# Delta recurrence: the order of the two inner axes (sequence and head element) in its tensors

**Profiler page.** The page is one execution under the profiler, slowest core; times in us unless marked ns, Lnnn a source line. Parts: engine busy times, 40 slices in busy tenths (PEclk is TensorE's granted clock), DMA queues, the critical chain, the costliest instruction groups (busy, mean ns, idle before and its releaser), DMA issues. The chain is left out here.

```text
span 1499.1 us, 24331 instructions
## 1 busy us (share of the span) xinstructions
PE 1234.9 (82%) x7003; PEld 880.0 (59%) x7003; DVE 1104.0 (74%) x2827; ACT 880.6 (59%) x1493; POOL 118.4 (8%) x253
## 2 busy tenths in 40 slices
PE   3888888888874899999999969979999999614675
PEld 2555555555563677877777753457777776412554
DVE  6666666666559677777777773869988888696997
ACT  3555555555443789988898874666666666012332
POOL 0101010101003000000000000000000000002462
PEclk9999999999955899999999987989999999856798
DMA  5000000000000111111111100000000000000000
GB/s 181 2 1 0 0 0 0 0 0 0 1 1 0 46 48 44 46 45 42 42 49 42 48 9 1 1 1 1 1 0 0 0 0 0 11 5 1 14 14 28
DMA packets 21852, 27.12 MB, mean 18 GB/s; under 512 B 1665, under 2 KB 11378, under 8 KB 21810
## 3 DMA queue, kind: packets, MB, share of 16 engines
q1 hardware_dynamic: 21810, 26.61, 5.9%
HBM read 24.37 MB, written 2.23 MB: 18 GB/s over the span
## 5 line engine op out<-in xcount | busy, mean ns | idle before, releaser
L1075 DVE TENSOR_TENSOR ffn_hl<-ffnw_w1n,ffn_hh 128x512 fp32r<-128x512 f32 x256 | 172.0, 690 | 96.0 <-ACT ffn_hh L1057 90.7
L601 ACT ACTIVATE att_prob<-bank 128x384 f32<-128x384 f32 x256 | 111.6, 488 | 169.2 <-PE bank L427 169.2
L1051 ACT ACTIVATE ffnw_w1n<-bank,ffn_b1T 128x512 f32<-128x512 f32 x256 | 176.1, 688 | 28.1 <-PE bank L1017 17.0
L1492 ACT ACTIVATE delta_kwq<-bank 128x512 f32<-128x512 f32 x192 | 182.4, 1154 | 13.9 <-PE bank L1435 13.9
L676 DVE TENSOR_REDUCE att_mx<-bank 128x3 f32<-128x384 f32 x256 | 130.2, 552 | 70.7 <-PE bank L413 70.7
L1057 ACT ACTIVATE ffn_hh<-ffnw_w1n 128x512 fp32r<-128x512 f32 x256 | 162.0, 633 | 8.0
L1445 PE MATMUL bank<-delta_mkq,const 128*128 128x256 f32 x256 | 120.9, 640 | 5.4 <-DVE delta_corr L1523 5.4
L1435 PE MATMUL bank<-delta_kq,delta_sel 128*128 (+1 forms) x512 | 116.2, 381 | 0.0
L1015 PE MATMUL bank<-ffn_xh,ffn_w1h 128*128 (+1 forms) x256 | 102.0, 398 | 2.3 <-DVE ffnw_w2n L1116 2.3
L1435 PEld LDWEIGHTS bank<-delta_kq,delta_sel 128*128 128x128 f32 x512 | 96.2, 190 | 12.5
L1025 PE MATMUL bank<-ffn_hh,ffn_w2h 128*128 128x512 f32 x256 | 101.2, 395 | 0.7 <-DVE ffn_hl L1075 0.7
(11 more groups left out here) (235 smaller groups left out, 2637.4 us busy)
## 6 DMA issues: line engine op xcount, KB each, us to landing
ffnw_w2n<-gates SPq DMA_DIRECT2D x64, 256.0 KB, 3.2
x<-in_L_attn_x SPq DMA_DIRECT2D x4, 512.0 KB, 6.1
ffnw_w2n<-in_L_ffn_w SPq DMA_DIRECT2D x1, 2048.0 KB
out_x<-x SPq DMA_DIRECT2D x8, 256.0 KB, 2.2
const<-in_const SPq DMA_DIRECT2D x1, 400.0 KB
fp_wdn<-in_L_ffn_w_down SPq DMA_DIRECT2D x1, 176.0 KB, 2.4
gates<-ffn_gT SPq DMA_DIRECT2D x8, 16.0 KB
fp_wgn<-in_L_ffn_w_gate SPq DMA_DIRECT2D x2, 64.0 KB, 1.9
```

The source lines that it names most:

```text
L601: act.activation(prob[:, g % 2, r, :], bank[A_BANK + r][:, 0:3 * P], ACT.Exp).then_inc(p_ready, 1)
L1051: act.activation(hid[:, n % 4, :], bank[n % 4][:, :], ACT.Gelu_apprx_tanh, bias=b1T[:, n:n + 1]).then_inc(hid_ready, 1)
L1075: dve.tensor_tensor(hl[:, n % 4, :], hid[:, n % 4, :], hh[:, n % 4, :].bitcast(F32), ALU.subtract).then_inc(hl_ready, 1)
L1492: act.activation(to[:, :, e:e + 2].rearrange("p n e -> p e n"), bank[RING[m % EARLY]][:, :].rearrange("p (e n) -> p e n", e=2), ACT.Identi ...
```

**Starting point.**

| | before |
|---|---|
| time, median of 3 runs | 1500.93 us (1500.18 to 1501.7) |
| the profiled execution's own time | 1500.85 us |
| its span | 1499.1 us |
| TensorE matmul (PE) busy | 1234.9 us (82%) |
| TensorE weight load (PEld) busy | 880.0 us (59%) |
| VectorE (DVE) busy | 1104.0 us (74%) |
| ScalarE (ACT) busy | 880.6 us (59%) |
| GpSimd (POOL) busy | 118.4 us (8%) |
| granted TensorE clock, mean | 0.92 |

**Reference program.**

```python
def out_step(M, xs):
    qt, kt, vt = xs
    yt = jnp.einsum('bhnde,bhne->bhnd', M, qt)
    Mk = jnp.einsum('bhnde,bhne->bhnd', M, kt)
    kouter = kt[..., None, :]
    M = M - alpha * (Mk[..., None] * kouter) + beta * (vt[..., None] * kouter)
    return (M, yt)
```

**Change tried.** In kwq, mkq, state, outer, pair and near the axes (b, e) are swapped to (e, b), and every access is rewritten to match; no instruction is added or removed. VectorE's halves of eight sequences become runs of eight elements; the sum over e reads its input at a stride of 16 elements, where it was contiguous; TensorE's sum and ScalarE's evictions go over 16 neighbours, where they had a stride of eight elements.

```diff
-            kwq = sbt("kwq", [P, 2, 3, SUB, NS, B, DH])
-            mkq = sbt("mkq", [P, 2, (NS + 1) * SUB, B, DH])
+            kwq = sbt("kwq", [P, 2, 3, SUB, NS, DH, B])
+            mkq = sbt("mkq", [P, 2, (NS + 1) * SUB, DH, B])
-            state = sbt("state", [P, 2, B, DH])
+            state = sbt("state", [P, 2, DH, B])
-            outer = sbt("outer", [P, 2, SUB, HB, DH])
-            pair = sbt("pair", [P, 2, 2, HB, DH])
-            near = sbt("near", [P, 2, HB, DH])
+            outer = sbt("outer", [P, 2, SUB, DH, HB])
+            pair = sbt("pair", [P, 2, 2, DH, HB])
+            near = sbt("near", [P, 2, DH, HB])
...
-                        rows = mkq[:, par, 0:NS * SUB].rearrange("p (n t) b e -> p e t n b", n=NS)
+                        rows = mkq[:, par, 0:NS * SUB].rearrange("p (n t) e b -> p e t n b", n=NS)
...
-                            to = kwq[:, k, PLACE[m // 4]].rearrange("p t n b e -> p (t n b) e")
+                            to = kwq[:, k, PLACE[m // 4]].rearrange("p t n e b -> p e (t n) b")
                             e = 2 * (m % 4)
-                            act.activation(to[:, :, e:e + 2].rearrange("p n e -> p e n"),
-                                           bank[RING[m % EARLY]][:, :].rearrange("p (e n) -> p e n", e=2),
+                            act.activation(to[:, e:e + 2],
+                                           bank[RING[m % EARLY]][:, :].rearrange("p (e m b) -> p e m b", e=2, b=B),
                                            ACT.Identity).then_inc(spread_in, 1)
...
-                                    now = state[:, k % 2, bs, :]
+                                    now = state[:, k % 2, :, bs]
...
                                         ins = dve.tensor_tensor(
-                                            mkq[:, par, k * SUB:(k + 2) * SUB, bs, :],
-                                            now.unsqueeze(1).broadcast_to((P, 2 * SUB, HB, DH)),
-                                            kwq[:, par, XQ:XW + 1, :, k, bs, :].rearrange("p x t b e -> p (x t) b e"),
+                                            mkq[:, par, k * SUB:(k + 2) * SUB, :, bs],
+                                            now.unsqueeze(1).broadcast_to((P, 2 * SUB, DH, HB)),
+                                            kwq[:, par, XQ:XW + 1, :, k, :, bs].rearrange("p x t e b -> p (x t) e b"),
                                             ALU.mult)
                                     elif op == 1:
                                         ins = dve.tensor_reduce(dot[:, part],
-                                                                mkq[:, par, (k + 1) * SUB:(k + 2) * SUB, bs, :], AX.X,
+                                                                mkq[:, par, (k + 1) * SUB:(k + 2) * SUB, :, bs]
+                                                                .rearrange("p t e b -> p t b e"), AX.X,
                                                                 ALU.add)
...
                                         ins = dve.tensor_tensor(
-                                            outer[:, part], kwq[:, par, XK, :, k, bs, :],
-                                            u.unsqueeze(3).broadcast_to((P, SUB, HB, DH)), ALU.mult)
+                                            outer[:, part], kwq[:, par, XK, :, k, :, bs],
+                                            u.unsqueeze(2).broadcast_to((P, SUB, DH, HB)), ALU.mult)
```

More of the change, by code:

```diff
@@ L1539, in steps @@
                                     bs = slice(part * HB, (part + 1) * HB)
-                                    now = state[:, k % 2, bs, :]
+                                    now = state[:, k % 2, :, bs]
                                     u = ub[:, par, :, k, bs]
-                                    nxt = state[:, (k + 1) % 2, bs, :]
+                                    nxt = state[:, (k + 1) % 2, :, bs]
                                     if ready[part] is not None:
```

**Effect.** The kernel now needs 0.52% less time.

The change made the kernel 0.5% faster: 1494.94 us, median of 19 runs, against 1501.7 us for the kernel before in the same rounds, ratio 0.9948 (95% interval 0.9937 to 0.9959). The medians differ by 6.8 us, a fifth of the 36 us that the sum in the prediction gave. The profiled execution took 1494.77 us, 6.1 us less than the one before.

What follows compares the result with a forecast made beforehand. The prediction took TensorE to bound the delta recurrence, then VectorE; 30.8 us of VectorE's idle time, 3.9 us of the last sum and about 1 us at first fills gave 36 us off: 1467 us, 8 in 10 between 1459 and 1493.

Steps and rivals of the forecast that it cites:

- TensorE bounded the recurrence, and its strided sum cost double: Delta recurrence: TensorE busy 270.00 of 270 us; the y sum's 16 records, 7.54 us, should get 3.9 us shorter per block.
- VectorE becomes the bound: Delta recurrence: with TensorE needing 14.6 us per block, VectorE sets the pace, 16.4 us per block instead of 18.51.
- VectorE's instructions keep their lengths: VectorE in the recurrence: the condition for the 36 us gain, with the reduction staying at 414 ns, 128 times.
- the other case, a longer reduction: VectorE's reduction, reading every sixteenth element, pays for the stride: in full 30 us, given 15%; a part, another 20%.
- the sum of gains: Recurrence: 30.8 us of VectorE's idle time, 3.9 us at the last sum, about 1 us at first fills: 36 us.
- the first fills: First fills of the recurrence: a gain of about 1 us.
- the case of the full price: VectorE's reduction pays ScalarE's 0.9 ns per element, 233 ns x 128 = 30 us, ending near 1495 us; chance 15%.
- VectorE's idle time, 30.8 us: Delta recurrence: all of VectorE's idle time, 270 - 239.2 = 30.8 us, comes off once VectorE is the bound.
- The last, exposed sum: End of the recurrence: the last y sum, 7.75 us long, gets half as long, a gain of 3.9 us.
- Shorter evictions only feed VectorE earlier: ScalarE's evictions in the recurrence, 1154 ns, get shorter, but ScalarE has idle time, so this only feeds VectorE earlier.
- The strongest way to slower: VectorE: reduction pays in full and the 128 products pay a quarter per element, 15 us more: about 1510 us; slower 0.06.

**Why the prediction was wrong.**

The cause of the outcome: the new order makes TensorE's sums over e up to half as long, which takes some 27 us off, and makes VectorE's reduction read every sixteenth element, which puts some 20 us back. The prediction had summed up 36 us of gain, to 1467 us with its doubts, and took VectorE's instructions to keep their lengths; that step failed (3). The recurrence, from its first spread matmul to the start of the last store of y, took 304.67 us in the kernel before. With TensorE's sum alone reading 16 neighbours the recurrence was 26.9 us shorter than before; with the whole change it was 7.2 us shorter; with the whole change and only the reduction put back to adjacent elements it was 27.6 us shorter, and the kernel took 1475.1 us instead of 1494.94 us. In steps that is -26.9 us for the sum, -0.7 us for all else that the layout changes, the evictions among it, and +20.4 us for the reduction: -7.2 us. The steps are differences of successive kernels, so they add up by themselves; what checks them is that the reductions' own added time, 20.6 us (3), agrees with the 20.4 us. Each length is that of one profiled execution.

1. **TensorE bounded the recurrence, and its strided sum cost double: right.** In the kernel before TensorE was busy for 270 of 270 us. The forecast was that the 16 records of a sum (two for each of eight matmuls) would fall from 7.54 to about 3.6 us. At full clock they take 3.72 us. That eight of the 16 sums would take 5.1 to 5.4 us at a lowered clock was not foreseen, but only the last of them, which nothing hides, showed in the time (6).

2. **VectorE becomes the bound: right.** It is busy for 262 of 270 us, where it was busy for 239, and TensorE now waits for it before every sum but the first.

3. **VectorE's instructions keep their lengths: wrong, and this is the step that failed.** The likeliest case assumed it; the other case, a longer reduction, was given 15% in full and 20% in part. With the whole change the reduction grew from 414 to 575 ns. Eight reductions per block make 8 x 161 = 1.29 us, and the 16 blocks 20.6 us, against 20.35 us found by putting back this one read. The trace of before had shown two engines, TensorE reading and ScalarE writing at a stride of 32 bytes, that took about twice as long (7.54 against 3.62 us for 16 records) and 1.7 times as long (1154 against 688 ns) as contiguous ones; to leave VectorE out of that as the likeliest case had no row behind it. When the kernel before was made to reduce over every eighth element, with nothing else changed, the reduction took 606 ns, so it is the order of the read and no neighbour that costs.
4. **The price of that case was too high, and the sum of gains as well; the two errors nearly cancelled.** ScalarE's 0.9 ns per element had been carried over (233 ns per reduction, 30 us); VectorE paid 161/256 = 0.63 ns. And the gains without it were put at 36 us and, with the reduction put back, were 27.6 us: 24.3 us between the first and the last correction, 2.1 us at the last sum and 1.1 us at the first fills, where the forecast had 30.8, 3.9 and 1 us. That is why 1495 us, named for the case of the full price, is the time that came: the mechanism of that case was right, the hit on the number is luck. Nor did the chances follow from that case: it was given 15%, and it ends only 0.4% under the kernel before, but a time that stays about the same had a chance of only 0.05.

5. **The term that was mis-sized: VectorE's idle time, 30.8 us.** All of it was counted as gain. A block's sum on TensorE waits for VectorE's correction, one short product. From the first block's correction to the last one's the kernel before took 1284.23 - 1014.96 = 269.27 us; with the reduction put back in the new kernel it took 1258.25 - 1013.30 = 244.95 us: 24.3 us less. The two stretches (us, PE, PEld, DVE, ACT and POOL busy, PEclk, DMA share, GB/s), the kernel before first:

```profile
1014.96:1284.23 269.27, 264.57 (x990) 186.74 (x988) 238.46 (x886) 168.87 (x183) 0.00 (x0) 1.00 0.00 0
...
1013.30:1258.25 244.95, 216.04 (x995) 186.87 (x993) 238.26 (x885) 102.26 (x183) 0.00 (x0) 0.96 0.00 0
```

VectorE is as busy in both, and its idle time fell from 30.8 to 6.7 us, not to nothing. What is left is no wait for TensorE: 2.4 us are six pauses of 0.4 to 0.5 us, one in every second block, where the loop over pairs of blocks turns. The profile lays them to ScalarE's evictions, but at the first, before 1064.50 us, the last eviction of that block had ended at 1056.45 us. The rest are gaps that the profile lays to no wait. So VectorE's own pace is 16.3 us in one block and 16.7 us in the next, near the 16.4 us of the forecast. Nor did TensorE hold up every block: the first three steps from correction to correction took 48.42 us in both kernels, and the whole gain lies in the other twelve, which fell from 18.40 to 16.38 us on average.

6. **The last, exposed sum: half right.** The last block's sum has no later work of VectorE to hide behind, and half of its 7.75 us, 3.9 us, was counted as gain. From the last correction to the last store it is 9.25 us before and 6.87 us after, 2.4 us less instead of 3.9. TensorE has now waited 10.9 us for that correction, its granted clock in the stretch is 0.71, and the 16 records take 5.37 us instead of 3.72 us.

The row that shows the clock, a stretch of the kernel after around that last sum (us, PE, PEld, DVE, ACT and POOL busy, PEclk, DMA share, GB/s):

```profile
1281.00:1287.00 6.00, 5.88 (x22) 5.03 (x22) 0.06 (x1) 0.00 (x0) 0.00 (x0) 0.71 0.01 3
```

7. **Shorter evictions only feed VectorE earlier: right.** With ScalarE's evictions alone changed in the kernel before they fell from 1154 to 597 ns, and the time stayed (ratio 0.9996, 0.9979 to 1.0012). The first correction came 24.82 us after the first spread matmul, 1.3 us sooner than before; about 1 us had been forecast.

8. **The strongest way to slower: did not come.** It had VectorE's products with the state pay for their new order as well, to some 1510 us. The products with operands in runs of eight took 686 ns, as before (688).

**What to carry to other kernels.**

A change of layout moves the stride from some engines to another, so price every reader and writer of the tensor in the new order, above all on the engine that will be the bound once the present one is relieved. A strided reduction cost the recurrence 1.1 us where TensorE was the bound (606 ns each) and 20 us where VectorE was (575 ns each): a cost that is hidden in the kernel before is not hidden in the one after. And the idle time of the next engine overstates the gain: here 24.3 of 30.8 us came off. Closer, and readable in the trace of before, is what a block takes less at that engine's own pace, times only those blocks that the relieved engine did hold up: 12 x (18.40 - 16.33) = 24.8 us, where 24.3 us came off.

**What the runs showed of the hardware.**

- VectorE's reduction of 256 fp32 elements took 411 to 414 ns over adjacent elements, 575 ns at a stride of 64 bytes and 606 ns at 32 bytes. That the shorter stride costs more was not expected and is not explained here.
- TensorE's granted clock fell in some of the short stretches behind a wait for VectorE. In the kernel after, the sum that followed a wait of 3.19 us took 3.72 us at full clock, and the next, behind a wait of 2.79 us, took 5.41 us in a stretch with a granted clock of 0.72, between the lower of its two levels (1.2 GHz) and the full one (2.4 GHz). The length of the wait alone doesn't sort them, and what does stays open. In the middle of the recurrence it cost nothing, since VectorE was the bound: the block from 1050.36 us, whose sum took 5.41 us, lasted 17.65 us, and the one from 1121.80 us, whose sum took 3.72 us, 17.64 us. The stretches around the two sums that differ (us, PE, PEld, DVE, ACT and POOL busy, PEclk, DMA share, GB/s):

```profile
1118.00:1136.00 18.00, 14.81 (x72) 12.80 (x71) 17.63 (x62) 7.26 (x13) 0.00 (x0) 1.00 0.00 0
1140.00:1146.00 6.00, 5.81 (x21) 4.89 (x22) 5.51 (x20) 3.04 (x6) 0.00 (x0) 0.72 0.00 0
```
